# Token rows out of an expert layer, and a reordered attention stage, in a three-stage kernel

### What is the reference?

```python
# attention, for each batch entry
x = layer_norm(h, ...); xn = layer_norm(x, ...)
q, k, v = split(xn @ W_qkv.T)
scores = (einsum(q + u, k) + rel_shift(einsum(q + v_bias, p))) / sqrt(DK)
out = softmax(scores) @ v @ W_out.T + b_out          # h = h + out

# experts: each gets a fixed share of the tokens
x_attn = normed @ attn_w.T + attn_b + xf
h1 = gelu(einsum('meti,ehi->meth', tok, fc1_w) + fc1_b)
y = einsum('meth,edh->metd', h1, fc2_w) + fc2_b
out = gelu(y @ next_w.T + next_b)                    # h = h + out
```

### What was edited?

In the expert block the operands of the second layer trade places: the activations HG are the stationary operand in blocks of 128 tokens, the folded weights move, and the result has token rows. The bias is then a row and can't be ScalarE's per-partition bias: VectorE adds it from PSUM into a new tile Z (`biased`), ScalarE takes the GELU in place, a few instructions later in its order, and VectorE adds the residual from Z. `turn_back` is gone. The bias rows come once, by a trip through DRAM, into all partitions (cnE). VectorE's steps are written out instead of looped. In the attention block `divide` stands ahead of `norm_h` and `norm_y` in VectorE's order, and two of the four scalings of the second `apply_x` are issued one step earlier on ScalarE.

```diff
@@ attention, ScalarE
+                    def apply_rows(first, count):
+                        for b in range(first, first + count):
+                            last = act.activation(Xn[:, b, :], Y[:, b, :], ACT.Identity, scale=rs[:, 1, b:b + 1], bias=nb[:, b:b + 1])
+                        return last
...
                             if more and b == 1:
                                 copy_x(g + 1, 0)
+                                after(act, s_xtp, (g + 1) * 2)
+                                apply_rows(4, 2)
...
-                            if more and b in (0, 2):
-                                apply_x(g + 1, b // 2)
+                            if more and b == 0:
+                                apply_x(g + 1, 0)
+                            if more and b == 2:
+                                apply_rows(6, 2).then_inc(s_xn, 1)
@@ attention, VectorE
                                 add_scores(*later(g, s, b + 1))
-                            if more_2 and b in (1, 2):
-                                norm_h(g + 2, s, b - 1)
-                            if more_2 and b in (6, 7):
-                                norm_y(g + 2, b - 6)
                             if b:
                                 divide(g, b - 1)
                             elif earlier:
                                 divide(g - 1, GB - 1)
                             if earlier and b in (0, 4):
                                 residual(g - 1, 1 - s, b // 4)
+                            if more_2 and b in (1, 2):
+                                norm_h(g + 2, s, b - 1)
+                            if more_2 and b in (6, 7):
+                                norm_y(g + 2, b - 6)
@@ experts, TensorE
                     def second(k, s, half, c):
                         pe.wait_ge(s_gl, k * 8 + (4 * half + c + 1))
-                        if c == 0 and (half or not (isinstance(k, int) and k == 0)):
-                            pe.wait_ge(s_gt, k * 2 + half)
-                        last = pe.matmul(psum[2][:, 0:512], W2n[s][:, c, :], HG[half][:, c, :], start=(c == 0), stop=(c == FC - 1))
+                        if c == 0 and not (isinstance(k, int) and k == 0):
+                            pe.wait_ge(s_z, k * 2 + half - 1)
+                        for b in range(4):
+                            last = pe.matmul(psum[2][:, half * 512 + b * D:half * 512 + (b + 1) * D], HG[half][:, c, b * N:(b + 1) * N], W2n[s][:, c, :],
+                                             start=(c == 0 and b == 0), stop=(c == FC - 1 and b == 3))
...
-                            if half:
-                                turn_back(k, s, 0)
...
-                        turn_back(k, s, 1)
@@ experts, ScalarE
-                    def gelu_out(k, s, half):
-                        act.wait_ge(s_y3, k * 2 + half + 1)
-                        if not (isinstance(k, int) and k == 0):
-                            act.wait_ge(s_nx, k * 2 + half - 1)
-                        act.activation(GT[half][:, :], psum[2][:, 0:512], ACT.Gelu, bias=cn2[s][:, 0:1]).then_inc(s_gt, 1)
+                    def gelu_out(k, half):
+                        act.wait_ge(s_z, k * 2 + half + 1)
+                        act.activation(Z[half][:, :, :], Z[half][:, :, :], ACT.Gelu).then_inc(s_gt, 1)
...
-                            gelu_out(k, s, half)
+                                if c == 1 and half:
+                                    gelu_out(k, 0)
+                                if c == 1 and not half and not (isinstance(k, int) and k == 0):
+                                    gelu_out(k - 1, 1)
@@ experts, VectorE
+                    def biased(k, e, half):
+                        v.wait_ge(s_y3, k * 2 + half + 1)
+                        v.tensor_tensor(Z[half][:, :, :], psum[2][:, half * 512:half * 512 + 512].rearrange("p (b d) -> p b d", b=4),
+                                        cnE[:, e:e + 1, :].to_broadcast([128, 4, D]), ALU.add).then_inc(s_z, 1)
...
-                        v.tensor_tensor(rows, psum[2][:, 512:1024].rearrange("p (b d) -> p b d", b=4), rows, ALU.add).then_inc(s_r3, 1)
+                        v.tensor_tensor(rows, Z[half][:, :, :], rows, ALU.add).then_inc(s_r3, 1)
...
-                        final(k, s, e, 0)
+                        if k:
+                            final(k - 1, 1 - s, (k - 1) // 2, 1)
+                        biased(k, e, 0)
                         if more:
                             scaled(k + 1)
-                        if not last_two:
+                        final(k, s, e, 0)
+                        if k + 2 < NG:
                             first_norm(k + 2, s, mv3, rs3)
+                        biased(k, e, 1)
                         if more:
                             attended(k + 1, 1 - s)
-                        final(k, s, e, 1)
```

More of the change, by code:

```diff
@@ L50, in build @@
     c_dram = nc.dram_tensor("c_dram", (2, N, GB), f32).ap()
+    cn_dram = nc.dram_tensor("cn_dram", (D, EXPERTS), f32).ap()
     f_dram = nc.dram_tensor("f_dram", (GB, HEADS // 2, N * (N + 1) * 2), f32).ap()
@@ L563, in build @@
         c1 = [sb(f"c1{s}", [128, FC]) for s in range(2)]
-        cn2 = [sb(f"cn2{s}", [128, 1]) for s in range(2)]
+        s_cd = sem("s_cd")
+        s_ce = sem("s_ce")
+        s_z = sem("s_z")
         Hn = [sb(f"Hn{s}", [128, GB, D]) for s in range(2)]
@@ L606, in build @@
         s_gt = sem("s_gt")
-        s_nx = sem("s_nx")
         s_r3 = sem("s_r3")
@@ L783, in expert_folded @@
                     def expert_folded(s):
-                        sp.wait_ge(s_cn, 2)
                         sp.wait_ge(s_wn, EXPERTS // 2)
                         sp.dma_start(W2n[s][:, :, :].rearrange("h c d -> h (c d)"), WN[:, 0, :]).then_inc(s_w[s], 16)
-                        sp.dma_start(cn2[s][:, :], cn[:, 0:1]).then_inc(s_w[s], 16)
                     def round_(g, s):
@@ L792, in round_ @@
                             if isinstance(g, int) and g == NG - 3:
+                                if b == 1:
+                                    sp.wait_ge(s_cn, 2)
+                                    sp.dma_start(cn_dram, cn[:, :]).then_inc(s_cd, 16)
+                                if b == 3:
+                                    sp.wait_ge(s_cd, 16)
+                                    sp.dma_start(XA[1][:, :], cn_dram.rearrange("d e -> (d e)").partition_broadcast(128)).then_inc(s_cd, 16)
                                 if b == 6:
@@ L1145, in apply_x @@
                         after(act, s_xtp, g * 2 + half - 1)
-                        for b in range(4 * half, 4 * half + 4):
-                            last = act.activation(Xn[:, b, :], Y[:, b, :], ACT.Identity, scale=rs[:, 1, b:b + 1], bias=nb[:, b:b + 1])
-                        last.then_inc(s_xn, 1)
+                        apply_rows(4 * half, 4).then_inc(s_xn, 1)
                     def copy_x(g, half):
@@ L1474, in build @@
             HG = [sb3(f"HG{s}", [128, FC, 512]) for s in range(2)]
-            GT = [sb3(f"GT{s}", [D, 512]) for s in range(2)]
+            Z = [sb3(f"Z{s}", [128, 4, D]) for s in range(2)]
+            cnE = sb3("cnE", [128, EXPERTS, D])
             def steps(eng, body):
@@ L1500, in weights @@
                         sp.dma_start(W2n[s][:, :, :].rearrange("h c d -> h (c d)"), WN[:, e, :]).then_inc(s_w[s], 16)
-                        sp.dma_start(cn2[s][:, :], cn[:, e:e + 1]).then_inc(s_w[s], 16)
                     def put_factors(k):
@@ L1524, in _ @@
                         if k and k + 1 < NG:
-                            sp.wait_ge(s_gt, k * 2)
+                            sp.wait_ge(s_y3, k * 2)
                             weights(k + 1)
@@ L1597, in step @@
                     def step(k, s, e, more):
-                        pe.wait_ge(s_w[s], e * 64 + 64)
+                        pe.wait_ge(s_w[s], e * 48 + 48)
                         for half in range(2):
@@ L1621, in copy_xf @@
                         act.activation(XFT[:, :], psum[0][:, :], ACT.Copy).then_inc(s_ft, 1)
-                    def gelu_out(k, s, half):
-                        act.wait_ge(s_y3, k * 2 + half + 1)
-                        if not (isinstance(k, int) and k == 0):
-                            act.wait_ge(s_nx, k * 2 + half - 1)
-                        act.activation(GT[half][:, :], psum[2][:, 0:512], ACT.Gelu, bias=cn2[s][:, 0:1]).then_inc(s_gt, 1)
+                    def gelu_out(k, half):
+                        act.wait_ge(s_z, k * 2 + half + 1)
+                        act.activation(Z[half][:, :, :], Z[half][:, :, :], ACT.Gelu).then_inc(s_gt, 1)
                     def step(k, s, e, more):
-                        act.wait_ge(s_w[s], e * 64 + 64)
+                        act.wait_ge(s_w[s], e * 48 + 48)
                         for half in range(2):
@@ L1637, in step @@
                                                bias=c1[s][:, c:c + 1]).then_inc(s_gl, 1)
-                            gelu_out(k, s, half)
+                                if c == 1 and half:
```

(31 more changed lines are left out.)

### What does the profiler show before the change?

How to read it: one execution, slowest core, us unless ns; L and a number is a source line. 1 busy time by engine, 2 the same in 40 slices (tenths; PEclk the granted TensorE clock), 3 DMA queues, 4 the chain that set the end, 5 groups by cost and what they waited for, 6 DMA issues and landing times. The chain is left out here.

```text
span 1428.8 us, 22913 instructions
## 1 busy us (share of the span) xinstructions
PE 1107.2 (77%) x7819; PEld 628.2 (44%) x7819; DVE 1069.9 (75%) x2550; ACT 736.3 (52%) x1104; POOL 468.7 (33%) x303
## 2 busy tenths in 40 slices
PE   5688688800001889989998899888998799999998
PEld 2333333300001455655665555565565544444443
DVE  4789999989996478777878888877788555555541
ACT  5533323300000577777777777777776344444443
POOL 0000000000001266667666666666765311111110
PEclk9899989955555699999999999999999999999999
DMA  3211211014444388888888888889899544444431
GB/s 117 70 60 60 118 59 59 0 44 163 168 166 140 115 240 240 256 263 254 251 255 249 247 259 247 254 255 263 248 282 265 163 138 147 148 150 146 148 120 50
DMA packets 215713, 245.64 MB, mean 172 GB/s; under 512 B 15565, under 2 KB 197325, under 8 KB 214093
## 3 DMA queue, kind: packets, MB, share of 16 engines
q1 hardware_dynamic: 215629, 244.48, 55.5%
HBM read 134.75 MB, written 105.50 MB: 168 GB/s over the span
## 5 line engine op out<-in xcount | busy, mean ns | idle before, releaser
L865 POOL TENSOR_TENSOR S_all<-S_all,mx 128x1024 f32<-128x1024 f32 x128 | 242.7, 1896 | 224.7 <-DVE mx L1331 224.7
L1183 ACT ACTIVATE FS<-bank 128x1024 f32<-128x1024 f32 x128 | 145.5, 1136 | 107.4 <-PE bank L973 105.9
L973 PE MATMUL bank<-KTm,QU 32*128 32x256 f32 x1024 | 182.1, 428 | 21.0 <-PE bank L973 20.7
L973 PE MATMUL bank<-Pm,QV 32*128 32x256 f32 x1024 | 185.2, 435 | 3.5 <-DVE S_all L1327 2.3
L1327 DVE TENSOR_TENSOR S_all<-bank,BD 128x1024 f32<-128x1024 f32 x128 | 156.5, 1222 | 37.7 <-PE bank L973 35.3
L1331 DVE TENSOR_REDUCE mx<-S_all 128x8 f32<-128x1024 f32 x128 | 156.2, 1220 | 4.4
L1636 ACT ACTIVATE HG<-bank,c 128x512 f32<-128x512 f32 x128 | 87.7, 686 | 123.3 <-PE bank L1575 120.1
L837 POOL MEMSET mhalf<- 128x8 f32 x1 | 0.1, 104 | 447.5 <-POOLq L190 447.5
L1189 ACT ACTIVATE PT<-bank 128x1024 f32<-128x1024 f32 x128 | 131.0, 1023 | 26.7 <-PE bank L1025 24.3
L1025 PE MATMUL bank<-ident,S_all 128*128 128x128 f32 x1024 | 136.4, 276 | 6.6 <-POOL S_all L865 5.5
L1025 PEld LDWEIGHTS bank<-ident,S_all 128*128 128x128 f32 x1024 | 114.4, 141 | 44.8 <-issue 44.5
(11 more groups left out here) (207 smaller groups left out, 2305.0 us busy)
## 6 DMA issues: line engine op xcount, KB each, us to landing
f_dram<-FS SPq DMA_DIRECT2D x128, 516.0 KB, 4.3
BD<-f_dram SPq DMA_DIRECT2D x128, 512.0 KB, 5.3
Hr<-h_dram SPq DMA_DIRECT2D x32, 512.0 KB, 5.5
kk_dram<-KK SPq DMA_DIRECT2D x6, 2056.0 KB, 6.3
KK<-kk_dram SPq DMA_DIRECT2D x6, 2056.0 KB, 9.1
h_dram<-late SPq DMA_DIRECT2D x16, 512.0 KB, 3.6
Hx<-h_dram SPq DMA_DIRECT2D x16, 512.0 KB, 6.3
h_dram<-Hr SPq DMA_DIRECT2D x16, 512.0 KB, 6.2
```

The lines of the kernel that those rows point to most:

```text
L865: pool.tensor_tensor(S[b % 4][:, :, :], S[b % 4][:, :, :], mx[:, b % 4, :].unsqueeze(2).to_broadcast([128, HEADS, N]), ALU.subtract).then_ ...
L973: return pe.matmul(bank[:, 2 * r * N:2 * (r + 1) * N], left[rows, :], right[rows, :, :], start=True, stop=True)
L1183: act.activation(FS[b % 4][:, :, 1:N + 1, :].rearrange("p a c z -> p a z c"), psum[0][:, :].rearrange("p (a z c) -> p a z c", a=HEADS // 2 ...
```

### How long did it take before?

| | before |
|---|---|
| median of three runs | 1433.18 us (1429.0 to 1434.24) |
| profiled execution: its own time | 1430.66 us |
| profiled execution: span in the trace | 1428.8 us |
| TensorE matmul busy | 1107.2 us (77%) |
| VectorE busy | 1069.9 us (75%) |
| ScalarE busy | 736.3 us (52%) |
| GpSimd busy | 468.7 us (33%) |
| TensorE busy, 700 to 860 us (attention) | 144.52 of 160 us |
| TensorE busy, 1250 to 1400 us (experts) | 149.99 of 150 us |

### What was expected?

The prediction took TensorE to set the pace in both changed stages. From 1433 us it subtracted 3 us for the expert stage and 12 us for attention, giving 1418 us, with a range of 1400 to 1435 us.

### What happened to the run time?

Change in run time: +1.1%.

The changed kernel takes 1445.05 us (median of four runs, 1444.76 to 1446.87) against 1432.6 us for the kernel before in the same comparison: a ratio of 1.0106, with a 95% interval of 1.0091 to 1.0121. It is slower by about 1%; the forecast was 1418 us, faster. The profiled execution has a span of 1442.9 us (before: 1428.8).

A forecast was written before the change was run, and what follows sets the result against it.

The forecast's parts named there:

- a gain of 12 us: Attention stage: a little under half of at most 26 us over 13 rounds, kept as 12 us of gain.
- TensorE sets the pace of both stages: Expert and attention stages: TensorE is the limit, the expert stage almost solid matmul, the attention stage nearly so.
- The two waits in attention that the change takes away: Attention, nine rounds: TensorE's waits of 9.4 us (copied sums) and 8.5 us (divided rows) go, at most 2 us a round.
- the forecast's 15: Whole kernel: the forecast gains of both stages together, 3 us in the expert stage and 12 us in attention.
- the statistics now delay the next maximum: Attention, VectorE: later statistics delay the maximum that starts GpSimd's centring, so of at most 26 us only 12 us is kept.
- The split of the scalings on ScalarE: Attention: copied sums no longer stand behind four scalings on ScalarE, a 9.4 us wait in nine rounds; no separate gain given.
- Expert stage, a gain of 3 us: Expert stage: some 14 us of transpose issue time goes, smaller instructions lose about 5 us, transposes partly filled waits; 3 us gain.
- the feared way of an unhidden load: Expert second layer: 1024 weight loads of 0.19 us unhidden add some 85 us, about 1490 us; slower by over 0.5%: chance 0.16.
- 5 us over 16 steps: Expert second layer: four 128-column instructions cost 0.45 us against 0.43 us for one of 512, losing about 5 us.

### Why was the prediction wrong?

The main cause of the measured outcome: with the division ahead of the first statistics (those of the loaded rows), VectorE's small scaling behind them, of eight numbers a partition, begins while GpSimd adds the output bias to the residual rows, and it is held until that addition ends. It takes 2.08 us instead of 0.51 us in each of 14 rounds of attention, the next sum of scores comes late by that, and TensorE, which needs the PSUM bank that this sum empties, waits 16.1 us from 700 to 1060 us where it had not waited before. The round grew from 39.62 to 40.79 us and the attention stage by 14.3 us, where a gain of 12 us had been forecast. With only VectorE's order changed in the kernel before, the time was 1445.68 us and the round 40.79 us, as with the whole change; with the bias addition moved one step earlier in the changed kernel, the scaling mostly fell to 0.17 us, the round to 39.22 us and the kernel to 1424.29 us. With VectorE's order put back, the kernel took 1427.42 us, and 1434.62 us with that addition moved as well, so moving it doesn't help by itself.

- TensorE sets the pace of both stages: right. In attention it was busy for 144.5 of 160 us before and 140.9 after (700 to 860 us); the loss reached the end as TensorE's waits.
- The two waits in attention that the change takes away, for the copied sums behind ScalarE's scalings and for the divided rows behind VectorE's statistics: right in kind. From 700 to 1060 us they fell from 17.9 to 8.8 us together. But a wait taken away is not all gain: with only the first statistics put back, which removes the stall, these waits were 4.9 us, some 1.4 us a round less, while the round fell by 0.66 us (39.62 to 38.96), and 5.5 us stood as a wait for the sum of scores. That kernel took 1420.95 us against 1429.36 us before, so without the stall the gain was about 8 us and not the forecast's 15.
- The step that failed is the next one: "the statistics now delay the next maximum", for which the forecast took half of the gain away and kept 12 us. The direction was seen, and was priced as a discount on the gain; a stall on GpSimd was not in it. The order's own delay was small: with the changed order and the bias addition one step earlier, the round is 39.22 us, 0.26 us longer than with the first statistics put back, while the addition in the way makes it 40.79 us. What was missed is that moving an operation on VectorE by under a microsecond changes what GpSimd does beside it. The starts that tell so were in the trace before: the scaling at 870.16 us and the bias addition at 870.60 us, a margin of 0.44 us, while the division put in front takes 0.49 us (0.20 and 0.29) and its wait more: after the change the scaling came 0.77 us later against the maximum ahead of it.
- The split of the scalings on ScalarE was counted as part of that gain. With VectorE's order put back, it took 6.8 us from the wait for the copied sums and 5.5 us came back as a wait for the sum of scores; the round stayed that of before (39.63 against 39.62 us). That the second wait had stood behind the first is inferred; no run takes the second away alone.
- The division ahead of the second statistics (those behind the first norm) was a gain, 0.67 us a round: with only the first statistics put back the kernel took 1420.95 us, a ratio of 0.9943, and the round 38.96 us instead of 39.63 with both put back.
- Expert stage, a gain of 3 us: right in mechanism, the size was off. Eight 128-column instructions took 1.05 us where 1.06 was assumed, so the weight loads were hidden; the feared way of an unhidden load, which would have given 1490 us, didn't come. But the step fell only from 17.85 to 17.81 us, 0.7 us over 15 steps. Of the transposes' 0.87 us in a step only 0.52 us came free: from first to second layer in the second half 1.85 us instead of 2.15 (the second layer then waits for the GELU), and from the projection to the next step's first layer 1.94 us instead of 2.16 (the first layer then waits for VectorE's sum). Almost as much was taken back. The eight blocks of the second layer take 0.90 us instead of 0.86 each, 5 us over 16 steps, as forecast. And in the first half the second layer starts 2.06 us behind the first instead of 1.88 in 12 of the 15 steps, about 2 us in all: that term the forecast did not have, and no run shows its cause. Together with its ends the stage is 1.2 us shorter.

### What carries over to other kernels?

Before an operation on VectorE is moved, look up in the timeline what GpSimd runs at its new place: here a scaling from SBUF to SBUF of 0.17 us took 2.08 us beside an addition on GpSimd, though not every operation is held. What such a stall costs is read where its chain reaches the busiest engine, here at a PSUM bank that VectorE empties for TensorE. And a reordering of several blocks is best tried one block at a time: here putting the first block back was worth 24 us (1445.05 against 1420.95), while the second block, left where the change put it, gained 6.5 us (1427.42 against 1420.95).

### What did the runs show of the hardware that was not expected?

A VectorE instruction on eight numbers a partition was held by a running GpSimd instruction to that one's end: 2.08 us beside an addition of 2.38 us, 0.51 us beside the end of a centring, 0.88 us beside a pushed-back one, 0.17 us beside nothing. In 13 of 14 rounds of either kernel the four scalings of rows that meet a centring take 1.87 to 1.88 us against 1.11 to 1.12 us for the other four (the first round: 2.47 us). The statistics themselves were not held: they took 0.86 us at 879.76 us, in the middle of a centring of 1.90 us.
